# The delta stage on 64-wide diagonal blocks: 64x64 tiles, an inverse and its transpose updated side by side, turns unrolled

### Which function is being tuned?

```python
def step(S, inp):
    q_t, k_t, v_t, g_t, b_t = inp
    S = S * jnp.exp(g_t)[..., None, None]
    kv = jnp.einsum('bhk,bhkv->bhv', k_t, S)
    delta = (v_t - kv) * b_t[..., None]
    S = S + k_t[..., :, None] * delta[..., None, :]
    o = jnp.einsum('bhk,bhkv->bhv', q_t, S)
    return (S, o)
_, o = jax.lax.scan(step, S0, (qT, kT, vT, gT, bT))
...
```

### What does the change do?

Every per-head matrix is held as its two 64x64 blocks, one under the other: 128 partitions by 4 heads by 64. A helper, `blocks`, multiplies head by head, each head as two 64x64x64 matmuls on partitions 0 to 63 and 64 to 127, with outputs in the same rows. The copy of the transpose at each level is replaced by a product: a level now computes `rr`, then the update of `tt` (not in the last level) and the update of `xx`, both from `rr`, and VectorE subtracts both. The first transpose becomes a product with a 64-wide identity. Masks for the 64-wide blocks come with one more small load. The loop over turns is written out eight times. The state steps stay as they are.

```diff
     with ctx:
...
+        ident_c, le_c, gt_c = (s.masks[:, k, :] for k in range(3))
+        half = [slice(C * c, C * (c + 1)) for c in range(NC)]
...
-        gm = pair("gm", [P, H, P])
+        gm = pair("gm", [P, H, C])
...
-        off = [pair(f"off{l}_", [P, H, P]) for l in range(2)]
+        off = [pair(f"off{l}_", [P, H, C]) for l in range(2)]
...
-        xx = pair("xx", [P, H, P])
-        tt = pair("tt", [P, H, P])
-        rr = pair("rr", [P, H, P])
+        xx = pair("xx", [P, H, C])
+        tt = pair("tt", [P, H, C])
+        rr = pair("rr", [P, H, C])
...
-        def over_turns(eng, turn):
-            with eng.Fori(0, TB - 1) as i:
-                turn(i, True)
-            turn(TB - 1, False)
...
+            return slice(i * P + b * T, (i + 1) * P + b * T)
+        def by_head(bank):
+            return bank[:, 0:HC].rearrange("p (h t) -> p h t", h=H)
...
-                    if more:
+                    if i + 1 < TB:
...
                     for b in range(B):
                         v.wait_ge(products[b], 2 * i + 1)
-                        v.tensor_tensor(at[b][:], s.bank[4 * b + 2][:].rearrange("p (h t) -> p h t", h=H), dmb[b][:],
-                                        ALU.mult).then_inc(at_done[b], 1)
+                        v.tensor_tensor(at[b][:], by_head(s.bank[4 * b + 2]), dmb[b][:], ALU.mult).then_inc(at_done[b], 1)
                         v.wait_ge(at_done[b], 2 * i + 1)
                         link(v.tensor_tensor(tt[b][:], at[b][:], bc(lvl[:, 0, :], 1, H), ALU.mult))
-                        v.tensor_tensor(xx[b][:], bc(s.ident[:], 1, H), tt[b][:], ALU.subtract).then_inc(x_done[b], 1)
+                        v.tensor_tensor(xx[b][:], bc(ident_c, 1, H), tt[b][:], ALU.subtract).then_inc(x_done[b], 1)
...
                     for l in range(1, LEVELS):
                         for b in range(B):
-                            v.wait_ge(dx_ready[b], i * L1 + l)
-                            x = (tt if l < L1 else xx)[b][:].rearrange("p h t -> p (h t)")
-                            v.tensor_tensor(x, x, s.bank[4 * b + (0 if l < L1 else 3)][:], ALU.subtract).then_inc(x_done[b], 1)
-                        if more and l <= B:
+                            if l < L1:
+                                v.wait_ge(d_ready[b], i * (L1 - 1) + l)
+                                v.tensor_tensor(tt[b][:], tt[b][:], by_head(s.bank[4 * b]), ALU.subtract).then_inc(tt_done[b], 1)
+                            v.wait_ge(dt_ready[b], i * L1 + l)
+                            v.tensor_tensor(xx[b][:], xx[b][:], by_head(s.bank[4 * b + 3]), ALU.subtract).then_inc(x_done[b], 1)
+                        if i + 1 < TB and l <= B:
                             v.wait_ge(kscaled[l - 1], 3 * i + 3)
                             stage(i + 1, l - 1)
...
                     for l in range(1, LEVELS):
                         for b in range(B):
                             a.wait_ge(r_ready[b], i * L1 + l)
-                            a.activation(rr[b][:].rearrange("p h t -> p (h t)"), s.bank[4 * b + 2][:], ACT.Copy).then_inc(r_done[b], 1)
-                            if l > 1:
-                                a.wait_ge(x_turned[b], i * (L1 - 1) + (l - 1))
-                                a.activation(xx[b][:].rearrange("p h t -> p (h t)"), s.bank[4 * b + 3][:], ACT.Copy).then_inc(x_copied[b], 1)
-                        if more and l == 2:
+                            a.activation(flat(rr[b]), s.bank[4 * b + 2][:, 0:HC], ACT.Copy).then_inc(r_done[b], 1)
+                        if i + 1 < TB and l == 2:
                             stage(i + 1)
...
+                        for c in range(NC):
+                            a.activation(wt[b][:, half[c]], s.bank[4 * b + (1, 0)[c]][:, 0:C], ACT.Copy).then_inc(wu_done[b], 1)
+                        a.activation(uu[b][:], s.bank[4 * b + 2][:, 0:HV], ACT.Copy).then_inc(wu_done[b], 1)
...
-                over_turns(a, turn)
+                for i in range(TB):
+                    turn(i)
...
+                def blocks(out, lhsT, rhs):
+                    for h in range(H):
+                        for rows in half:
+                            last = pe.matmul(out[rows, C * h:C * (h + 1)], lhsT[rows, h, :], rhs(rows, h), start=True, stop=True)
+                    return last
...
-                        gi = s.g[:, bass.ds(i + b * TB, 1), :].rearrange("p a h -> p (a h)")
-                        for h in range(H):
-                            pe.matmul(p0[:, P * h:P * (h + 1)], gm[b][:, h, :], le[:], start=True, stop=True)
+                        gi = s.g[:, i + b * TB, :]
+                        blocks(p0, gm[b], lambda rows, h: le_c[rows, :])
...
                             pe.wait_ge(spread[b], 2 * i + (k + 1))
-                            pe.matmul(s.bank[4 * b + 2 + k][:], kt[b][:], wide[b][:].rearrange("p h t -> p (h t)"), start=True,
-                                      stop=True).then_inc(products[b], 1)
+                            for rows in half:
+                                last = pe.matmul(s.bank[4 * b + 2 + k][rows, 0:HC], kt[b][:, rows], wide[b][:, :, rows], start=True, stop=True)
+                            last.then_inc(products[b], 1)
...
-                        for h in range(H):
-                            last = pe.transpose(s.bank[4 * b][:, P * h:P * (h + 1)], xx[b][:, h, :], s.ident[:])
-                        last.then_inc(t_turned[b], 1)
+                        blocks(s.bank[4 * b], xx[b], lambda rows, h: ident_c[rows, :]).then_inc(t_turned[b], 1)
                     for l in range(1, LEVELS):
                         for b in range(B):
                             if l == 1:
...
-                            if l == 2:
-                                pe.wait_ge(at_done[b], 2 * i + 2)
-                            pe.wait_ge(x_done[b], i * LEVELS + l)
+                            else:
+                                pe.wait_ge(tt_done[b], i * (L1 - 1) + (l - 1))
                             pe.wait_ge(off_done[b], i * L1 + l)
-                            for h in range(H):
-                                last = pe.matmul(s.bank[4 * b + 2][:, P * h:P * (h + 1)], off[l % 2][b][:, h, :], tt[b][:, h, :],
-                                                 start=True, stop=True)
-                            last.then_inc(r_ready[b], 1)
-                            if l > 1:
-                                for h in range(H):
-                                    last = pe.transpose(s.bank[4 * b + 3][:, P * h:P * (h + 1)], tt[b][:, h, :], s.ident[:])
-                                last.then_inc(x_turned[b], 1)
+                            blocks(s.bank[4 * b + 2], off[l % 2][b], lambda rows, h: tt[b][rows, h, :]).then_inc(r_ready[b], 1)
                         for b in range(B):
                             pe.wait_ge(r_done[b], i * L1 + l)
-                            if l > 1:
-                                pe.wait_ge(x_copied[b], i * (L1 - 1) + (l - 1))
-                            for h in range(H):
-                                if l < L1:
-                                    last = pe.matmul(s.bank[4 * b][:, P * h:P * (h + 1)], xx[b][:, h, :], rr[b][:, h, :], start=True, stop=True)
-                                else:
-                                    last = pe.matmul(s.bank[4 * b + 3][:, P * h:P * (h + 1)], rr[b][:, h, :], xx[b][:, h, :], start=True, stop=True)
-                            last.then_inc(dx_ready[b], 1)
+                            if l == 1:
+                                pe.wait_ge(at_done[b], 2 * i + 2)
+                            pe.wait_ge(x_done[b], i * LEVELS + l)
+                            if l < L1:
+                                blocks(s.bank[4 * b], xx[b], lambda rows, h: rr[b][rows, h, :]).then_inc(d_ready[b], 1)
+                            blocks(s.bank[4 * b + 3], rr[b], lambda rows, h: xx[b][rows, h, :]).then_inc(dt_ready[b], 1)
...
-                        for h in range(H):
-                            pe.matmul(s.bank[4 * b + 1][KD * h:KD * (h + 1), 0:P], kg[b][:, KD * h:KD * (h + 1)], xx[b][:, h, :],
-                                      start=True, stop=True)
-                        for h in range(H):
-                            last = pe.matmul(s.bank[4 * b + 2][:, VD * h:VD * (h + 1)], xx[b][:, h, :],
-                                             tok[b][:, P + VD * h:P + VD * (h + 1)], start=True, stop=True)
-                        last.then_inc(wu_ready[b], 1)
+                        for c, rows in enumerate(half):
+                            for h in range(H):
+                                pe.matmul(s.bank[4 * b + (1, 0)[c]][KD * h:KD * (h + 1), 0:C], kg[b][rows, KD * h:KD * (h + 1)], xx[b][rows, h, :],
+                                          start=True, stop=True)
+                        blocks(s.bank[4 * b + 2], xx[b], lambda rows, h: tok[b][rows, P + VD * h:P + VD * (h + 1)]).then_inc(wu_ready[b], 1)
...
```

(149 more changed lines are left out.)

8 lines of the change are left out of this document (2 added, 6 removed).

### What did one profiled run look like?

One profiled execution on the slowest core, in us unless ns is written; L12 is line 12 of the kernel. 1 busy time (PEld: TensorE's weight loads), 2 busy tenths in 40 slices (PEclk: granted clock), 3 DMA queues, 4 the chain that ended last, 5 costly groups with the idle time before them and its releaser, 6 DMA issues. The chain is left out here.

```text
span 1589.4 us, 22678 instructions
## 1 busy us (share of the span) xinstructions
PE 1264.8 (80%) x7986; PEld 987.6 (62%) x7986; DVE 1087.2 (68%) x1896; ACT 688.3 (43%) x1437; POOL 608.9 (38%) x347
## 2 busy tenths in 40 slices
PE   2569999999984769367769999999976878878785
PEld 1247787778773537332227777777546867777675
DVE  6855666655656422534687888887249999999996
ACT  5553333333332234438863333332344453544533
POOL 0033554333532000024301111110048989888895
PEclk9769999999996669769989999999889899889999
DMA  1000000000000020010000000001100000000000
GB/s 42 15 1 1 0 0 0 0 0 0 0 1 10 1 57 1 1 45 1 0 27 1 0 0 0 0 0 37 50 1 0 1 0 0 0 0 0 0 0 27
DMA packets 16873, 12.75 MB, mean 8 GB/s; under 512 B 3895, under 2 KB 14652, under 8 KB 16700
## 3 DMA queue, kind: packets, MB, share of 16 engines
q1 hardware_dynamic: 16828, 12.18, 2.7%
HBM read 11.12 MB, written 1.05 MB: 8 GB/s over the span
## 5 line engine op out<-in xcount | busy, mean ns | idle before, releaser
L1759 PE MATMUL bank<-diag_recip_z,selected 128*128 128x128 f32 x2048 | 272.5, 293 | 82.4 <-DVE selected L1818 80.2
L1733 POOL TENSOR_TENSOR sums<-sim 128x1024 f32<-128x1024 f32 x128 | 320.3, 2527 | 34.8 <-DVE selected L1818 34.8
L1759 PEld LDWEIGHTS bank<-diag_recip_z,selected 128*128 128x128 f32 x2048 | 256.9, 205 | 108.0 <-DVE selected L1818 98.3
L1818 DVE SCALAR_TENSOR_TENSOR selected<-sums,best,soft 128x1024 f32<-128x1024 f32 x128 | 276.8, 2191 | 4.3 <-issue 2.5
L477 POOL TENSOR_TENSOR off<-at,levels 128x512 f32<-128x512 f32 x80 | 117.4, 1485 | 201.7 <-DVE at L511 163.9
L1782 ACT ACTIVATE soft<-sums,neg_max 128x1024 f32<-128x1024 f32 x128 | 144.9, 1144 | 81.4 <-POOL sums L1733 80.5
L1392 POOL TENSOR_TENSOR vb<-v_tern,beta_k 128x512 f32 (+1 forms) x32 | 33.3, 1042 | 273.3 <-PE bank L1517 233.7
L1166 POOL TENSOR_TENSOR raw<-rope_part 128x512 f32<-128x512 f32 x32 | 42.5, 1329 | 235.5 <-DVE rope_part L1062 235.5
L642 PE MATMUL bank<-tt,off 128*128 128x128 f32 x640 | 93.7, 297 | 5.4 <-DVE tt L533 4.8
L642 PEld LDWEIGHTS bank<-tt,off 128*128 128x128 f32 x640 | 85.6, 210 | 6.9 <-issue 6.9
L579 ACT ACTIVATE rr<-bank 128x512 f32<-128x512 f32 x80 | 47.8, 597 | 95.4 <-PE bank L642 95.4
(11 more groups left out here) (364 smaller groups left out, 2659.0 us busy)
## 6 DMA issues: line engine op xcount, KB each, us to landing
w<-L_ffn_W SPq DMA_DIRECT2D x8, 256.0 KB
x<-L_attn_x SPq DMA_DIRECT2D x2, 512.0 KB, 4.6
wq_bn<-L_ffn_w_q SPq DMA_DIRECT2D x1, 1024.0 KB, 5.0
out<-pk_out SPq DMA_DIRECT2D x4, 256.0 KB, 2.3
wk<-L_attn_WkT SPq DMA_DIRECT2D x1, 512.0 KB, 3.9
wv<-L_attn_WvT SPq DMA_DIRECT2D x1, 512.0 KB, 4.9
wq<-L_attn_WqT SPq DMA_DIRECT2D x1, 512.0 KB, 3.4
wo<-L_attn_WoT SPq DMA_DIRECT2D x1, 512.0 KB, 4.8
```

Source lines behind the costliest of these rows:

```text
L1733: g.tensor_tensor(sums[h % RING][:], bc(sim[u][:, h, :], 2, NK), bc(sim[u][:, PH + h, :], 1, NK), ALU.add).then_inc(sums_done, 1)
L1759: last = pe.matmul(ct[j // 4][:, P * (j % 4):P * (j % 4 + 1)], sel[h % RING][:, P * j:P * (j + 1)], diag[u][:, h, :], start=h == 0 and j % ...
L1818: v.scalar_tensor_tensor(sel[r][:], sums[r][:].rearrange("p i j -> p (i j)"), best[u][:, h, PK - 1:PK], soft[r][:], ALU.is_ge, ALU.mult).t ...
```

### How long did it take before?

| | |
|---|---|
| Time, median of 3 runs | 1594.08 us (1591.96 to 1594.79) |
| Span of the profiled execution | 1589.4 us |
| Busy over the span | PE 1264.8 us, DVE 1087.2 us, ACT 688.3 us, POOL 608.9 us |
| From 107 to 493 us (the delta stage) | PE 351.05 us, DVE 233.13 us, ACT 130.98 us, POOL 159.52 us, granted clock 0.96 |
| From 500 to 540 us (the stage behind it) | PE 17.34 us, granted clock 0.67 |
| One turn, first matmul to first matmul of the next | 248.44 to 296.52 us |
| In it: decays, products, first transposes | 248.44 to 260.39 us |
| In it: five levels | 260.39 to 285.08 us |
| In it: products with the inverse | 285.08 to 287.86 us |
| In it: the two state steps | 287.86 to 296.52 us |

### What did the forecast say?

TensorE was taken to bound the delta stage, busy 351 of 386 us. Savings of about 10 us a turn, 80 us in eight, less a few us for a lower clock, gave 1515 us, range 1485 to 1565 us.

### Did it help?

Faster: a run takes 6.5% less time than it did.

The changed kernel takes 1492.38 us (median, 1487.08 to 1493.61) against 1594.43 us for the kernel before beside it: a ratio of 0.9355, interval 0.9334 to 0.9375, or 102 us less. Nearly all of it is in the delta stage: from the last state step to the end of the span there are 1099.9 us before and 1098.4 us after.

What follows compares the result with a forecast made beforehand.

Steps and rivals of the forecast that it cites:

- The overlap of the tiles: Delta stage on TensorE: matmuls on the two diagonal 64x64 tiles overlap, a four-head product costing about 0.55 us against 0.95 us.
- The way to the slower side: Delta stage: diagonal tiles do not overlap, a product costs 1.1 us, a level 6.5 us, ending near 1600 us; slower 0.09.
- The sum: Savings over one 48.1 us turn of the delta stage: about 10 us a turn, 80 us in eight.
- The opening: Start of a turn, a chain of ScalarE and VectorE operations on half the elements: loses 3.5 to 4.5 of 12 us.
- the products with the inverse: Products in each delta-stage turn that use the inverse: they lose 1 us a turn.
- Level one: First of the five levels in a delta-stage turn: it loses 1 us.
- The levels behind it: Levels two to five of a delta-stage turn: together they lose about 4 us.
- VectorE was to hold two levels: Levels one and two: with the next turn's staging VectorE becomes the limit, near 4 us a level.
- a lower clock: TensorE that waits more may be granted less clock, as behind the stage (0.67); a few us taken off.
- the end of the loop over turns: Writing out the loop over the delta stage's turns: worth little.

### Why was the prediction right, and where its sum was off?

**The main cause.** The delta stage lost 12.76 us a turn (48.08 to 35.32 us), 102 us in eight, because two limits fell together. On TensorE a product of four heads went from 0.95 to 0.47 us, since the two diagonal 64x64 tiles work at the same time; on ScalarE, VectorE and GpSimd the operations that stand between the products went from 512 to 256 elements (a subtraction from 0.685 to 0.41 us). Without either one most of the gain is gone. With both matmuls of a pair put on the same tile a product took 0.93 us and a full-clock turn 46.03 us, 2 us less than before the change, and the whole kernel 1703.57 us once the granted clock had fallen. With the tiles overlapping (and the transposes made as before) but every elementwise operation at its old width the shortest turns took 42.76 us, 5.3 us less than before, and the whole kernel, at a lower clock, 1570.75 us against 1593.10 us, 22 us less. With both, and the transposes made as before, it took 1483.08 us. The shares can't be added: each limit hides what the other gains.

**The overlap of the tiles: right.** The prediction inferred it from other shapes, matmuls on different column parts of the array, and expected 0.55 us a product; it was 0.47 us. The Trainium skill, TensorEngine Tiling (Array Packing), section Tiling Modes, Key Properties, states that different tiles can load weights and multiply in parallel; the trace agrees, with 0.47 us where the tiles alternate and 0.93 us on one tile.

**The way to the slower side** was tiles that don't overlap: 1.1 us a product, 6.5 us a level, about 1600 us. With every pair on one tile a product measured 0.93 us and a level 5.60 us; at full clock in every turn that would have ended near 1578 us (an estimate: 1492 us and 8 x 10.71 us), so it was sized too dear. What it left out, the clock, made that kernel 1703.57 us.

**The sum: 80 us forecast, 102 us measured.** The opening (3.5 to 4.5 us forecast, 3.65 measured) and the products with the inverse (1 us forecast, 1.01 measured) held. Three terms were too small. Level one was put at 1 us and gave 2.53: before the change it waited on VectorE's scaling of the keys, and those operations last about as long as the GpSimd operation beside them. GpSimd's were halved too, so a 128x128 operation on VectorE took 0.82 to 0.84 us beside GpSimd where it had taken 1.35 to 1.39. The levels behind it were put at 4 us and gave 5.26: VectorE was to hold two levels at about 4 us each, and it held one, at 4.93 us; and the last level, which has four products instead of six, was counted like the others, it seems, and took 2.32 us. Last, a few us were taken off for a lower clock that didn't come: 0.99 over the stage against 0.96 before. So the forecast was right in its mechanism, and its terms for the levels were too small by 2.8 us a turn.

**The loop.** That the end of the loop over turns is worth little was right: the kernel before with nothing changed but its turns written out took 1591.72 us against 1593.56 us.

**What the prediction did not see:** updating the transpose by a second product, instead of transposing and copying at each level, costs time. With transposes and copies back in its place the kernel took 1483.08 us, 9 us less. The count of products in levels two to four is the same; VectorE's staging of the next turn ends 1.7 us too late for one level in each of seven turns (11.8 us of waiting on TensorE), while the shorter last level gives back 0.9 us a turn. The second subtractions push the staging back to where it runs beside GpSimd's operations, and there it takes 3.6 us, against 2.0 us with the transposes back; the subtractions themselves, 0.33 us each from start to start, are the smaller part. That is about 5 us; 3 us more are two turns of the changed kernel at a lower clock, which the other run did not have.

### What carries over to other kernels?

Block-diagonal matrices of 64 pay on 64x64 tiles if neighbouring matmuls lie on different tiles: order them so that they alternate, and read the start-to-start time of a product, not its duration. Halve the elementwise work between the products in the same step, or the gain of TensorE turns into waits, and here into a lower clock as well (0.87 against 0.99). When one engine's limit falls, look for side work that runs ahead of the operation the chain waits for.

### What did the runs show of the hardware?

Order matters less than expected as long as both tiles have work close by: with four heads on one tile and then four on the other, a product took 0.58 us against 0.47 us in alternation, because records of the next group started among the last ones of the group before, 0.06 us apart or less.

The granted clock fell although TensorE hardly waited. With every pair on one tile TensorE was busy for at least 59.02 of each 60 us, and the clock went from 1.00 (120 to 180 us) to means of 0.71 and 0.64 in the next two stretches, back to 0.90 (420 to 480 us) and to 0.50, the lower of its two levels, at the end (540 to 600 us); at that level a product took 1.71 us. A busy TensorE alone doesn't explain it: with four heads on a tile in turn it was busy for 269.86 of 278 us at 1.00. What tells the two apart was not tried; the run on one tile also left the other half of the matrices uncomputed, so the data differ too.

A VectorE operation on 128x128 elements of two SBUF tensors took 0.28 us alone, 0.82 to 0.84 us beside GpSimd operations on 256 elements (0.81 us on average) and 1.35 to 1.39 us beside those on 512 (1.49 us on average). The Trainium skill, SBUF — State Buffer, section SBUF: two separate sides, calls their shared ports an exclusive lock held for the whole instruction; the trace agrees, with VectorE's time following the length of GpSimd's operations.
